# Weight pieces in four DMAs each between the row fetches, and lent indices loaded 16 at a time

**Profile.** One profiled execution on the slowest core, in us unless ns is written; L12 is line 12 of the kernel. 1 busy time (PEld: TensorE's weight loads), 2 busy tenths in 40 slices (PEclk: granted clock), 3 DMA queues, 4 the chain that ended last, 5 costly groups with the idle time before them and its releaser, 6 DMA issues.

```text
span 4145.0 us, 60722 instructions
## 1 busy us (share of the span) xinstructions
PE 1986.3 (48%) x9803; PEld 1695.0 (41%) x9803; DVE 810.9 (20%) x1356; ACT 33.4 (1%) x89; POOL 3020.2 (73%) x3206
## 2 busy tenths in 40 slices
PE   0000199302982049710697008950099401997729
PEld 0000087202861048610585007830088201886629
DVE  0010122201222113221122112220122211232301
ACT  0000000000000000000000000000000000000001
POOL 7777777777777777777777777777777777777740
PEclk9999999656996579855898558975599755998869
DMA  2222144331534324342343423434143431546535
GB/s 65 59 64 60 28 131 108 110 96 30 159 80 124 81 62 142 79 130 60 94 112 101 125 41 96 126 98 125 29 130 92 126 96 28 172 121 223 161 131 182
DMA packets 266992, 422.12 MB, mean 102 GB/s; under 512 B 94323, under 2 KB 124356, under 8 KB 266564
## 3 DMA queue, kind: packets, MB, share of 16 engines
q1 hardware_dynamic: 143456, 310.55, 23.0%
q0 software_dynamic: 102400, 105.06, 11.4%
q10 hardware_dynamic: 20708, 2.24, 2.3%
HBM read 417.57 MB, written 0.01 MB: 101 GB/s over the span
## 4 chain that ended last, share of the span: by engine, by line
POOL 45%; PE 19%; issue 17%; SPq 13%; DMA 4%; DVE 1%; POOLq 0%; ACT 0%; DVEq 0%
POOL rows L206 43%; PE sums L394 12%; SPq L525 10%; PE first_sum L364 7%; DMA rows<-in_emb_table,idx_b 2%; POOL shared L206 2%; SPq L174 2%; DMA weights<-in_w 1%; DVE pooled L260 1%; DMA rows<-in_emb_table,idx_a 0%; PE turned L347 0%; DMA shared<-in_emb_table,idx_b 0%; SPq L503 0%; DMA shared<-in_emb_table 0%; POOLq L229 0%
## 5 line engine op out<-in xcount | busy, mean ns | idle before, releaser
L206 POOL DMA_INDIRECT rows<-in_emb_table,idx_a x1792 | 1691.0, 944 | 549.2 <-issue 546.5
L206 POOL DMA_INDIRECT rows<-in_emb_table,idx_b x1280 | 1207.6, 943 | 390.6 <-issue 384.8
L364 PE MATMUL first_sum<-feat,weights 128*128 128x256 f32 (+1 forms) x1872 | 402.8, 373 | 1820.0 <-DVE feat L272 1756.5
L364 PEld LDWEIGHTS first_sum<-feat,weights 128*128 128x128 f32 x1872 | 336.8, 202 | 1863.5 <-issue 1818.9
L394 PE MATMUL sums<-hidden,weights 128*128 128x256 f32 (+1 forms) x4680 | 960.2, 366 | 159.2 <-DMA weights<-in_w 159.2
L394 PEld LDWEIGHTS sums<-hidden,weights 128*128 128x128 f32 x4680 | 824.8, 195 | 295.3 <-issue 198.9
L260 DVE TENSOR_REDUCE pooled<-rows 128x64 f32<-128x512 f32 x384 | 385.4, 1014 | 1519.9 <-DMA rows<-in_emb_table,idx_b 1240.3
L394 PE MATMUL sums<-feat,weights 128*128 128x256 f32 (+1 forms) x2808 | 563.1, 364 | 42.3 <-DMA weights<-in_w 42.3
L394 PEld LDWEIGHTS sums<-feat,weights 128*128 128x128 f32 x2808 | 497.8, 196 | 105.1 <-issue 45.0
L282 DVE SCALAR_TENSOR_TENSOR sums<-sums,vecs,feat 128x256 f32<-128x256 f32 (+1 forms) x351 | 162.6, 463 | 824.6 <-PE sums L394 817.6
L206 POOL DMA_INDIRECT shared<-in_emb_table,idx_b x128 | 120.8, 944 | 39.0 <-issue 39.0
(11 more groups left out here) (17 smaller groups left out, 20.4 us busy)
## 6 DMA issues: line engine op xcount, KB each, us to landing
shared<-in_emb_table SPq DMA_DIRECT2D x8192, 0.2 KB
shared<-in_emb_table ACTq DMA_DIRECT2D x8192, 0.2 KB
weights<-in_w SPq DMA_DIRECT2D x27, 3584.0 KB
weights<-in_w SPq DMA_DIRECT2D x27, 3072.0 KB
weights<-in_w SPq DMA_DIRECT2D x18, 3328.0 KB
weights<-in_w SPq DMA_DIRECT2D x18, 1664.0 KB
rows<-in_emb_table,idx_a POOLq DMA_INDIRECT x1792
rows<-in_emb_table,idx_b POOLq DMA_INDIRECT x1280
```

Of the source, the lines that this page charges most:

```text
L206: return pool.indirect_dma_start(out=to[:, at * DIM:(at + 1) * DIM], out_offset=None, in_=table, in_offset=bass.IndirectOffsetOnAxis(ap=id ...
L364: last = nc.tensor.matmul(first_sum[:, m, 0:N], block_of(j, k, m), feat[:, k, 0:N], start=(k == 0 and m % PER_BANK == 0), stop=(k == CHUNK ...
```

**Old kernel.**

| what | value |
| --- | --- |
| median of 3 runs | 4146.59 us |
| the profiled execution: its own time, its span | 4146.84 us, 4145.0 us |
| GpSimd busy | 3020.2 us (73%) |
| TensorE matmuls busy | 1986.3 us (48%) |
| VectorE busy | 810.9 us (20%) |
| chain that ended last: GpSimd, PE, issue, SP's queue | 45%, 19%, 17%, 13% |
| granted TensorE clock, mean | 0.797 |

**Task.**

```
pooled = emb_table[x].sum(axis=2)      # x: 2048 x 26 fields x 8 indices, table 125000 x 64, f32
feat = pooled.reshape(2048, 1664)
for w1, b1, w2, b2 in three blocks:    # hidden widths 1024, 1024, 512
    h = relu(feat @ w1 + b1)
    feat = relu(h @ w2 + b2 + feat)
return sigmoid(feat @ lin_w + lin_b)
```

**Change tried.** Each of the twelve weight pieces is loaded in four parts, cut along its rows, each with a DMA of its own; the parts are spread evenly over the row batches of a pass (over three quarters of them in most passes, over all of them in the first narrow pass), and the wait for the slot stands before a piece's first part. The lent indices are loaded into registers for each unit by itself, 16 at a time, so a wide pass has 64 batches of 16 rows instead of 32 of 32 (on ScalarE too). The indices themselves are brought in by one DMA per pass, unit and field, instead of two per field.

```diff
+    PARTS = 4
-        def rows_at(engine, f, p, units, q):
+        def rows_at(engine, f, p, units, u, q):
...
-                lent_at[f][q:q + 1, bass.ds(start, units * each)], engines=[engine],
+                lent_at[f][q:q + 1, bass.ds(start, QUARTERS * lent(units, u, f))], engines=[engine],
...
-                pe.wait_ge(weight_landed[j % WSLOTS], p * (PIECE_COUNT // WSLOTS * 16) + (j // WSLOTS + 1) * 16)
+                pe.wait_ge(weight_landed[j % WSLOTS],
+                           p * (PIECE_COUNT // WSLOTS * PARTS * 16) + (j // WSLOTS + 1) * PARTS * 16)
...
-                for q in range(BANDS):
-                    at = rows_at(ACT_ENGINE, 1, p, units, q)
-                    for n, (u, j, b) in enumerate(product(range(units), range(QUARTERS), range(LENT[1]))):
+                for q, u in product(range(BANDS), range(units)):
+                    at = rows_at(ACT_ENGINE, 1, p, units, u, q)
+                    for n, (j, b) in enumerate(product(range(QUARTERS), range(lent(units, u, 1)))):
...
-            def load_piece(j):
+            def load_part(j, part):
                 i, r0, r1, c0, c1 = PIECES[j]
-                to = weights[:, j % WSLOTS, 0:(r1 - r0) * (c1 - c0) * P]
-                sp.dma_start(to.rearrange("p (k c) -> p k c", k=r1 - r0),
-                             matrices[i].rearrange("(k p) c -> p k c", p=P)[:, r0:r1, c0 * P:c1 * P]
+                a, z = (r0 + (r1 - r0) * n // PARTS for n in (part, part + 1))
+                width = (c1 - c0) * P
+                to = weights[:, j % WSLOTS, (a - r0) * width:(z - r0) * width]
+                sp.dma_start(to.rearrange("p (k c) -> p k c", k=z - a),
+                             matrices[i].rearrange("(k p) c -> p k c", p=P)[:, a:z, c0 * P:c1 * P]
                              ).then_inc(weight_landed[j % WSLOTS], 16)
...
-            def next_piece(p, j, more):
-
-                if j + WSLOTS < PIECE_COUNT or more:
+            def next_part(p, j, part):
+
+                if part == 0:
                     piece_used(p, j)
-                    load_piece((j + WSLOTS) % PIECE_COUNT)
+                load_part((j + WSLOTS) % PIECE_COUNT, part)
...
-            def stage(p, units, after, after_units, before, pieces, bands):
+            def stage(p, units, after, after_units, before, over):
...
-                for q in range(BANDS):
-                    fetch(p, units, q)
-                    while loaded < min(pieces, pieces * (q + 1) // bands):
+                parts = (WSLOTS if before is None else PIECE_COUNT) * PARTS
+                batches = list(product(range(BANDS), range(units)))
+                for n, (q, u) in enumerate(batches):
+                    fetch(p, units, u, q)
+                    for loaded in range(loaded, min(parts, int(parts * (n + 1) / (over * len(batches))))):
                         if before is None:
-                            load_piece(loaded)
+                            load_part(loaded // PARTS, loaded % PARTS)
                         else:
-                            next_piece(before, loaded, True)
+                            next_part(before, loaded // PARTS, loaded % PARTS)
                         loaded += 1
...
-            stage(WIDE_PASSES - 1, WIDE, WIDE_PASSES, 1, WIDE_PASSES - 2, PIECE_COUNT, BANDS * 3 // 4)
-            stage(WIDE_PASSES, 1, WIDE_PASSES + 1, 1, WIDE_PASSES - 1, PIECE_COUNT, BANDS)
-            stage(WIDE_PASSES + 1, 1, None, None, WIDE_PASSES, PIECE_COUNT, BANDS * 3 // 4)
-            for j in range(PIECE_COUNT):
-                next_piece(PASSES - 1, j, False)
+            stage(WIDE_PASSES - 1, WIDE, WIDE_PASSES, 1, WIDE_PASSES - 2, 0.75)
+            stage(WIDE_PASSES, 1, WIDE_PASSES + 1, 1, WIDE_PASSES - 1, 1)
+            stage(WIDE_PASSES + 1, 1, None, None, WIDE_PASSES, 0.75)
+            for j in range(PIECE_COUNT - WSLOTS):
+                for part in range(PARTS):
+                    next_part(PASSES - 1, j, part)
```

More of the change, by code:

```diff
@@ L32, in build_rec @@
     IDX_HALF = 7
-    LENT = (4, 4)
+    LENT = {2: ((4, 4), (4, 4)), 1: ((4, 4),)}
     LAST = CHUNKS - 1
@@ L47, in build_rec, with lent, band_start @@
     assert OWN % SLOTS == 0 and ROW_BYTES == 1 << ROW_SHIFT
+    def lent(p_units, u, f):
+        return LENT[p_units][u][f]
+    ALL_PASSES = [(p * WIDE, WIDE) for p in range(WIDE_PASSES)] + [
+        (WIDE_PASSES * WIDE + p, 1) for p in range(NARROW_PASSES)]
+    BAND_OF_PASS = {(units, f): QUARTERS * sum(lent(units, u, f) for u in range(units))
+                    for units in (WIDE, 1) for f in range(FPC)}
+    def band_start(p, units, f):
+        wide, narrow = BAND_OF_PASS[WIDE, f], BAND_OF_PASS[1, f]
+        return p * wide if units == WIDE else p * narrow + WIDE_PASSES * (wide - narrow)
+    BAND_ALL = [band_start(PASSES, 1, f) for f in range(FPC)]
     matrices = [w for pair in zip(w1s, w2s) for w in pair]
@@ L110, in build_rec @@
         idx_b = sb("idx_b", [P, WIDE, (CHUNKS - IDX_HALF) * FPC * BAG], r_x.dtype)
-        lent_idx = [sb(f"lent_idx_{f}", [BANDS, UNITS * QUARTERS * LENT[f]], r_x.dtype) for f in range(FPC)]
-        lent_at = [sb(f"lent_at_{f}", [BANDS, UNITS * QUARTERS * LENT[f]], r_x.dtype) for f in range(FPC)]
+        lent_idx = [sb(f"lent_idx_{f}", [BANDS, BAND_ALL[f]], r_x.dtype) for f in range(FPC)]
+        lent_at = [sb(f"lent_at_{f}", [BANDS, BAND_ALL[f]], r_x.dtype) for f in range(FPC)]
         rows = sb("rows", [P, SLOTS, BAG * DIM])
@@ L168, in build_rec @@
         table_bytes = table.bitcast(U8).rearrange("v b -> (v b)")
-        def rows_at(engine, f, p, units, q):
-            each = QUARTERS * LENT[f]
-            start = units_before(p, units) * each
+        def rows_at(engine, f, p, units, u, q):
+            start = band_start(p, units, f) + QUARTERS * sum(lent(units, v, f) for v in range(u))
             _, vals = nc.values_load_multi_w_load_instructions(
-                lent_at[f][q:q + 1, bass.ds(start, units * each)], engines=[engine],
+                lent_at[f][q:q + 1, bass.ds(start, QUARTERS * lent(units, u, f))], engines=[engine],
                 min_val=0, max_val=(VOCAB - 1) * ROW_BYTES,
@@ L185, in row_of, with lent_source, lent_place @@
             return table_bytes[bass.ds(at, ROW_BYTES)].rearrange("(a c) -> a c", a=1)
[L187 to L193, removed]
+        def lent_source(p, u, f):
+            first, units = ALL_PASSES[p]
+            n = first + u
+            return r_x[n * P:(n + 1) * P, FIELDS - FPC + f, 0:lent(units, u, f)].rearrange(
+                "(j q) b -> q j b", q=BANDS)
+        def lent_place(p, u, f):
+            _, units = ALL_PASSES[p]
+            each = lent(units, u, f)
+            start = band_start(p, units, f) + QUARTERS * sum(lent(units, v, f) for v in range(u))
+            return lent_idx[f][:, start:start + QUARTERS * each].rearrange("q (j b) -> q j b", b=each)
+        LENT_LOADS = [sum(units * FPC for _, units in some) for some in (ALL_PASSES[:1], ALL_PASSES[1:])]
         block = ctx.enter_context(nc.Block())
@@ L221, in gather @@
                         pool.sem_inc(fields_begun, 1)
-                        for b in range(LENT[f], BAG):
+                        for b in range(lent(units, u, f), BAG):
                             column(shared[:, u, f, :], b, idx, u, col + b).then_inc(pool_landed[u][f], 16)
@@ L241, in _, with landed_by @@
             dve.sem_inc(fields_pooled, BASE)
+            def landed_by(p, units, of, u, f):
+                wide, narrow = of(lent(WIDE, u, f)), of(lent(1, 0, f))
+                if units == WIDE:
+                    return (p + 1) * wide
+                return (p + 1) * narrow + WIDE_PASSES * (wide - narrow)
             def pool_fields(p, units, start, end):
@@ L249, in pool_fields @@
                     if g == LAST:
[L250 to L254, removed]
+                        dve.wait_ge(pool_landed[u][f], landed_by(p, units, lambda n: BAG - n, u, f) * 16)
+                        for j in range(QUARTERS):
+                            dve.wait_ge((sp_landed, act_landed)[f][u][j],
+                                        landed_by(p, units, lambda n: n, u, f) * (BANDS * 16))
                         source = shared[:, u, f, :]
@@ L305, in one_pass, with place_rows @@
                     nc.vector.tensor_copy(logits[:, 0:N], first_sum[0:1, 0, 0:N]).then_inc(logits_copied, 1)
-            def place_rows(u0, u1):
+            def place_rows(p0, p1):
                 for f in range(FPC):
-                    each = QUARTERS * LENT[f]
+                    start = band_start(p0, ALL_PASSES[p0][1], f)
+                    end = BAND_ALL[f] if p1 == PASSES else band_start(p1, ALL_PASSES[p1][1], f)
                     nc.vector.tensor_single_scalar(
-                        lent_at[f][:, u0 * each:u1 * each], lent_idx[f][:, u0 * each:u1 * each],
+                        lent_at[f][:, start:end], lent_idx[f][:, start:end],
                         ROW_SHIFT, op=ALU.logical_shift_left).then_inc(lent_at_ready, 1)
```

(45 more changed lines are left out.)

**Estimate beforehand.** GpSimd was taken to pace the wide passes and SP to bound the two narrow ones; 10 + 16 + 7 - (42 - 13) is +4, less about 2 for quicker landing, gave 4148 us, 8 times in 10 between 4133 and 4168.

**After the run.** The kernel needs nearly the same time, 0.27% more.

The changed kernel takes 4157.9 us (median of 11 runs, 4156.65 to 4160.2) against 4146.8 us before: a ratio of 1.0027 with a 95% interval of 1.0018 to 1.0037. It is slower by about 11 us. The profiled execution took 4158.18 us with a span of 4156.3 us; before it was 4145.0.

The account below looks back on a forecast made before the run.

Parts of the forecast that it names:

- within 0.2% of the old time: Whole kernel: the changed time stays within 0.2% of the time before; chance 0.42.
- slower by over 0.2%: Whole kernel: the change makes it slower by over 0.2%; chance 0.32.
- the wide passes keep their length: Seven wide passes: GpSimd sets the pace, so 64 batches of 16 take about the time of 32 double ones.
- the first narrow pass ends about 10 us late: First narrow pass: wait after batch 20, not 22; SP ends near 3777, not 3762; next pass starts about 10 us late.
- a further 2 us come off for quicker landing: End of the sum: about 2 us taken off the +4 because rows land quicker.
- the second narrow pass comes out 6 us shorter: Second narrow pass: 16 us of issues plus 7 of waiting, against stalls falling from 42 to 13 us.
- 42 us of stalls: Second narrow pass before the change: some 42 us stalled behind whole pieces; parts take most away, 13 us stay.
- 16 us of issues: Second narrow pass: parts add 36 DMA issues of 0.45 us, costing 16 us.
- 7 us of waiting: Second narrow pass: the first part asks for the first piece one batch earlier, some 7 us of waiting.
- a demand of about 240 GB/s: Second narrow pass: two parts per 7.5 us batch ask for more than the roughly 190 GB/s where stalls were seen.
- the time might fall to 4136 us if all the stalls went: Strongest way to faster: stalls are bursts only, all 42 us vanish, about 4136 us; faster by over 0.2% given 0.26.

**Why the prediction was right in its mechanism and short in its sum.**

The main cause: splitting the pieces moved SP's waits for weight slots two batches (of 16 row fetches) earlier in the first of the two narrow passes, where TensorE's pace decides when SP goes on, so SP had two batches more to fetch after the release and ended that pass 11.5 us later. With the parts shifted back behind the old batches in that pass alone, the time fell from 4157.9 to 4145.1 us; with whole pieces of the kernel before moved two batches ahead in that pass alone, it rose from 4147.2 to 4160.4. The issues of the added DMAs cost time too, but by themselves they don't make the loss: nearly all of them are still there in the kernel that took 4145.1 us, and shorter stalls pay for them.

- The forecast was 4148 us, between 4133 and 4168. The measured 4157.9 us lies in that range, but the range is wide: the most likely outcome was said to be within 0.2% of the old time (0.42), and it came out 0.27% slower (slower by over 0.2% was given 0.32).
- That the wide passes keep their length: right. SP began the first narrow pass at 3503.27 us against 3502.78.
- That the first narrow pass ends about 10 us late, because the wait for the eighth piece stands after batch 20 instead of 22: right in mechanism, nearly right in size. It ended 11.5 us later, 0.5 us of which was there when it began. From the issue of the eighth piece to the end of the last batch it took 89.8 us instead of 73.6: two batches are 13 us, 18 parts cost 8 us against 2 us for four pieces, and so some 3 us of stalls went. The eighth piece was issued 1.2 us later, and the last row's landing of 1.77 instead of 7.61 us gave back 5.8.
- That a further 2 us come off for quicker landing: wrong. The quicker landing of the first pass's last row was in the 10 us already, and at the end of the second pass there was nothing to gain: the last row landed in 1.17 us, before in 1.21.
- That the second narrow pass comes out 6 us shorter, with 42 us of stalls (row fetches whose issue is held up behind weight DMAs) falling to 13, against 16 us of issues and 7 us of waiting: this is the term that was most off, by about 6 us. Before, SP's span from first to last row was 261.7 us: 209.9 us of batches (32 x 6.6, less the index load ahead of the first row), 5.4 of issues, 3.1 of waiting for TensorE, and so some 43 of stalls. After, it was 261.8 us: the same batches, about 23 of issues (48 at 0.41 to 0.55 us with their gaps), 9.5 of waiting, and so some 19 of stalls. About 24 us gained were paid out in full, 18 in issues and 6.4 in waiting. The 13 us were reasoned from a demand of about 240 GB/s, which two parts of one of the largest pieces make in a batch; from 3772 to 3990 us the core moved 188 GB/s after the change and 186 before it. Why 19 us of stalls stayed is not shown.
- The forecast was therefore about 1 us above the old time where 11 us were measured: 1.5 us are missing from the first pass, 2 were landing counted twice, and 6 are the second pass.
- That the time might fall to 4136 us if all the stalls went: they did not go. But the loss hung on the places of the parts and not on the splitting: with the parts three later in both narrow passes the kernel took 4140.0 us, 0.18% less than the kernel before (interval 0.08% to 0.28%).

**What to carry to other kernels.**

Cutting a transfer into parts that are spread over a loop also moves the wait ahead of the first part: look up in the trace whether the queue stands there, and count what it still has to do after the release. Where one queue serves two purposes in order, all that stands behind such a wait comes later, so place the first part where the whole piece was, and the rest behind it: so placed in both narrow passes, the parts made the kernel faster than whole pieces (4140.0 against 4147.2 us). What a queue gains in stalls is to be set against the issues that the parts add, about 0.4 to 0.55 us each here.

**What the runs showed of the hardware.**

A row fetch of 256 bytes on SP's queue is issued in some 0.3 us (16 in 5.09 us), but in the batches behind a weight piece of 1536 to 3584 KB one took up to 5.35 us in the kernel before, in its second narrow pass, which moved 155 GB/s on the average. The chain of that kernel, where a piece had gone out at 3956.44:

```profile
3962.98 5.35 SPq L525
```

With parts the longest row groups of a batch in the second narrow pass were like these, in the changed kernel's timeline:

```profile
3942.50 1.39 SPq L542 DMA_DIRECT2D weights<-in_w  x2
3945.22 7.69 SPq L564 DMA_DIRECT2D shared<-in_emb_table  x16
3952.96 0.85 SPq L542 DMA_DIRECT2D weights<-in_w  x2
3955.13 6.60 SPq L564 DMA_DIRECT2D shared<-in_emb_table  x16
3961.79 0.91 SPq L542 DMA_DIRECT2D weights<-in_w  x2
3964.03 8.40 SPq L564 DMA_DIRECT2D shared<-in_emb_table  x16
```

An undisturbed batch is 5.09 us; these lose 1.5 to 3.3 us each, although every part is a quarter of a piece. What makes the queue hold back an issue was not isolated by these runs.

The last row of a pass took longest to land with a whole piece ahead of it on the queue: 7.61 us in the kernel before, with a piece issued two batches earlier, 1.77 us in the changed kernel with parts, and 1.2 us at the end of the last pass, with nothing but rows for eight batches. What was issued shortly before is not all of it: with the parts three later in the first narrow pass the last row took 4.36 us, though there, as with the 1.77 us, one part had gone out a batch ahead and two the batch before that. The Trainium skill (DMA: Bandwidth & Descriptors, "Queues, rings and completion order") says that on each DMA engine the descriptors of one queue are consumed in ring order, though a later one may finish its write before an earlier one. The long landing behind a whole piece agrees with that order; what sets 1.77 apart from 4.36 us no run here shows.
